# Expert outputs written to DRAM by token from the expert stage, and read back with plain transfers

### What does this kernel compute?

```python
def _L0_ffn_ref(x, Wr, br, W1, b1, g1, be1, W2, b2, g2, be2):
    E, K, D, F, EPS = 8, 2, 128, 512, 1e-05
    def _layernorm(h, g, b): ...
    xt = x.reshape(-1, D)
    p = jax.nn.softmax(xt @ Wr + br, axis=-1)
    probs, idx = jax.lax.top_k(p, K)
    probs = probs / probs.sum(axis=-1, keepdims=True)
    h = jnp.einsum('td,edf->etf', xt, W1) + b1[:, None, :]
    h = _layernorm(jax.nn.relu(h), g1, be1)
    y = jnp.einsum('etf,efd->etd', h, W2) + b2[:, None, :]
    y = _layernorm(jax.nn.relu(y), g2, be2)
    gate = (jax.nn.one_hot(idx, E, dtype=x.dtype) * probs[..., None]).sum(axis=1)
    return jnp.einsum('te,etd->td', gate, y).reshape(B, S, D)

x = x + 0.5 * _L0_ffn_ref(_layernorm(x), ...)   # first and third layer
x = x + _L0_attn_ref(_layernorm(x), ...)        # second layer, the gated unit
```

### What was edited?

The rows that are sent to the experts carry two more columns, the token's number and its first expert, in 132 columns instead of 128. In the expert stage VectorE works out each slot's target row from them (first or second expert of which token; slots without a token go to rows behind), and POOL sends the unit's output there with 4 indirect DMAs, into `y2`, two blocks in token order. The store by SyncE and the gathers by POOL in the phases behind are gone: SyncE loads each group with two plain transfers. To go with it, the last layer norm's weight is multiplied in on VectorE, its scale on ScalarE, only its bias is added on POOL, and both scales of a unit are made in one pair of POOL instructions of twice the width. The last two units' bias is added on VectorE.

```diff
@@ -354,6 +356,8 @@
     dve.tensor_reduce(p.row[:, :, tiles_g], p.rt_t[:], AX.X, ALU.add).then_inc(p.route_row.sem, 1)
     dve.wait_ge(p.route_row.sem, p.route_row.at(4 * g + 3))
     dve.sem_inc(p.dve_passed.sem, 1)
+    dve.tensor_copy(p.xn[:, par, :, D], p.token[:, tiles_g])
+    dve.tensor_copy(p.xn[:, par, :, D + 1], p.rt_i[:, :, 0])
     dve.tensor_copy(p.send_row[:, par], p.row[:, :, tiles_g]).then_inc(p.route_row.sem, 1)
     dve.wait_ge(p.route_cnt.sem, p.route_cnt.at(2 * g + 1))
     dve.tensor_tensor(p.counts[:], p.counts[:], p.rt_c[:], ALU.add).then_inc(p.route_cnt.sem, 1)
...
@@ -427,50 +428,25 @@
     assert n[0] == NFIN
-def combine_rows_dve(dve, p):
...
-def combine_rows_pool(pool, p, g):
...
-def combine_pool(pool, p, g, taken, k):
...
-def combine_group_pool(pool, p, g, taken):
...
+def combine_load_sp(sp, p, g, taken):
+    sp.wait_ge(p.comb.sem, p.comb.at(TOP * TG * g))
     for k in range(TOP):
-        combine_pool(pool, p, g, taken, k)
-def combine_begin_pool(pool, p, taken):
+        sp.dma_start(taken[k].rearrange("p (j d) -> p j d", d=D),
+                     p.y2[k * NTOK + g * W:k * NTOK + (g + 1) * W, :].rearrange("(j p) d -> p j d", p=P))\
+          .then_inc(p.got.sem, 16)
+def combine_sp(sp, p, taken):
     for par in range(2):
-        pool.wait_ge(p.ystored[par].sem, p.ystored[par].at(0))
-    combine_group_pool(pool, p, 0, taken)
+        sp.wait_ge(p.ystored[par].sem, p.ystored[par].at(0))
+    for g in range(NG):
+        combine_load_sp(sp, p, g, taken)
 def combine_dve(dve, p, g, taken, ks=range(TOP)):
-    dve.wait_ge(p.got.sem, p.got.at(16 * TOP * TG * (g + 1)))
+    dve.wait_ge(p.got.sem, p.got.at(16 * TOP * (g + 1)))
     for k in ks:
         dve.wait_ge(p.comb.sem, p.comb.at(TG * (TOP * g + k)))
...
@@ -495,46 +471,23 @@
             sp.wait_ge(sent.sem, sent.at(8 * TOP * NT))
         sp.wait_ge(p.zeroed.sem, p.zeroed.at(16 * E))
     else:
-        sp.wait_ge(p.xt.sem, p.xt.at(k - 1))
+        sp.wait_ge(p.xld.sem, p.xld.at(k - 1))
     for j, row in enumerate(rows):
         sp.dma_start(p.slots[:, par, j, :], p.xs[bass.ds(row, P), :]).then_inc(p.loaded[par].sem, 16)
-def tiles_store_sp(sp, p, k, par):
...
 def moe_sp(sp, p):
     zero_rows_sp(sp, p)
     sp.wait_ge(p.fin.sem, p.fin.at(NFIN))
-    for k in range(STORE_LAG):
-        tiles_load_sp(sp, p, k, k % 2, k < 2)
-    with sp.Fori(STORE_LAG // 2, UNITS // 2) as i:
+    for k in range(2):
+        tiles_load_sp(sp, p, k, k, True)
+    with sp.Fori(1, UNITS // 2) as i:
         for m in range(2):
             tiles_load_sp(sp, p, 2 * i + m, m)
-            tiles_store_sp(sp, p, 2 * i + m - STORE_LAG, m)
-    for k in range(UNITS - STORE_LAG, UNITS):
-        tiles_store_sp(sp, p, k, k % 2)
...
+def moe_scale_act(act, p, k, par):
+    act.wait_ge(p.dve_c.sem, p.dve_c.at(NC * k + NC))
     for j in range(TG):
+        act.activation(p.yo[:, par, j, :], p.yo[:, par, j, :], ACT.Copy, scale=p.rs[:, 1 - par, TG + j:TG + j + 1])\
+           .then_inc(p.act_s.sem, 1)
+def moe_act_unit(act, p, k, par, ahead=True, last=False, behind=True):
+    for j in range(TG):
+        if j == TG - 1 and behind:
+            moe_scale_act(act, p, k - 3, 1 - par)
         act.wait_ge(p.hidT.sem, p.hidT.at(4 * k + j + 1))
         act.activation(p.rT[:, j % 2, :], p.bk[2 + j % 2][:], ACT.Copy).then_inc(p.act_t.sem, 1)
...
 def unit_x_low(dve, p, k, par):
     dve.wait_ge(p.xhd.sem, p.xhd.at(k + 1))
+    tiles_k = bass.ds(k * TG, TG)
+    token, first = p.slots[:, par, :, D], p.slots[:, par, :, D + 1]
+    dve.tensor_tensor(p.slot_k[:, 0], first, p.t_exw[:, bass.ds(k * TG + 1, TG)], ALU.not_equal).then_inc(p.slot_of.sem, 1)
+    dve.scalar_tensor_tensor(out=p.slot_k[:, 1], in0=first, scalar=0.0, in1=p.iota72[:, tiles_k],
+                             op0=ALU.is_lt, op1=ALU.mult).then_inc(p.slot_of.sem, 1)
+    dve.wait_ge(p.slot_of.sem, p.slot_of.at(4 * k + 2))
+    dve.scalar_tensor_tensor(out=p.slot_k[:, 2], in0=p.slot_k[:, 0], scalar=float(NTOK), in1=token,
+                             op0=ALU.mult, op1=ALU.add).then_inc(p.slot_of.sem, 1)
+    dve.wait_ge(p.slot_of.sem, p.slot_of.at(4 * k + 3))
+    dve.scalar_tensor_tensor(out=p.slot_row[:, tiles_k], in0=p.slot_k[:, 1], scalar=float(P), in1=p.slot_k[:, 2],
+                             op0=ALU.mult, op1=ALU.add).then_inc(p.slot_of.sem, 1)
     dve.tensor_tensor(p.xl[:, par, :], p.bk[6][:], f32(p.xh[:, par, :]), ALU.subtract).then_inc(p.xld.sem, 1)
...
     for j in range(TG):
-        dve.bn_aggr(p.mv2[:, par, j, :], p.st2[:, j, :]).then_inc(p.dve_b.sem, 1)
-def moe_c(dve, p, k, par):
-    dve.wait_ge(p.pl_g.sem, p.pl_g.at(NGT * k + 2))
-    y = p.y[:, par]
+        dve.bn_aggr(p.mv[:, 1 - par, TG + j, :], p.st2[:, j, :]).then_inc(p.dve_b.sem, 1)
+def moe_c(dve, p, k, par, first=False):
+    word = unit_word(dve, p, k)
+    if not first:
+        dve.wait_ge(p.pl_u.sem, p.pl_u.at(NU * (k - 1)))
+    dve.wait_ge(p.pl_s.sem, p.pl_s.at(2 * k + 4))
+    dve.sem_inc(p.dve_passed.sem, 1)
     for j in range(TG):
-        dve.tensor_scalar(y[:, j, :], y[:, j, :], p.mv2[:, par, j, 0:1], p.rs2[:, par, j:j + 1],
-                          ALU.subtract, ALU.mult).then_inc(p.dve_c.sem, 1)
-def moe_dve_unit(dve, p, k, par, ahead=True):
+        dve.scalar_tensor_tensor(out=p.yo[:, par, j, :], in0=p.y[:, par, j, :], scalar=p.mv[:, 1 - par, TG + j, 0:1],
+                                 in1=p.g2b[:, bass.ds(expert_of(word, j + 1) * D, D)],
+                                 op0=ALU.subtract, op1=ALU.mult).then_inc(p.dve_c.sem, 1)
+def moe_last_dve(dve, p, k, par):
+    word = unit_word(dve, p, k)
+    dve.wait_ge(p.dve_c.sem, p.dve_c.at(NC * k + NC))
+    dve.wait_ge(p.ystored[par].sem, p.ystored[par].at(32 * (k - par)))
+    for j in range(TG):
+        dve.scalar_tensor_tensor(out=p.yb[:, par, j, :], in0=p.yo[:, par, j, :], scalar=p.rs[:, 1 - par, TG + j:TG + j + 1],
+                                 in1=p.be2b[:, bass.ds(expert_of(word, j + 1) * D, D)],
+                                 op0=ALU.mult, op1=ALU.add).then_inc(p.dve_u.sem, 1)
+def moe_dve_unit(dve, p, k, par, ahead=True, first=False):
     moe_a(dve, p, k, par)
     if ahead:
         unit_x_low(dve, p, k + 2, par)
-    moe_c(dve, p, k - 2, par)
+    moe_c(dve, p, k - 2, par, first)
     moe_b(dve, p, k - 1, 1 - par)
 def moe_experts_dve(dve, p):
     for k in range(2):
         unit_x_low(dve, p, k, k)
-    combine_rows_dve(dve, p)
     moe_a(dve, p, 0, 0)
     unit_x_low(dve, p, 2, 0)
...
     moe_c(dve, p, UNITS - 2, 0)
+    moe_last_dve(dve, p, UNITS - 2, 0)
     moe_c(dve, p, UNITS - 1, 1)
-def moe_r(pool, p, k, par):
...
-def moe_g(pool, p, k, par):
...
-def moe_u(eng, p, k, par, passed, done, first=False):
...
+    moe_last_dve(dve, p, UNITS - 1, 1)
+def moe_scales(pool, p, m, par, hidden=True, out=True):
+    c = slice(0 if hidden else TG, 2 * TG if out else TG)
+    if hidden:
+        pool.wait_ge(p.dve_a.sem, p.dve_a.at(NA * m + NA))
+    if out:
+        pool.wait_ge(p.dve_b.sem, p.dve_b.at(NB * m))
+    pool.tensor_tensor(p.ve[:, c], p.mv[:, par, c, 1], p.eps8[:, c], ALU.add).then_inc(p.pl_s.sem, 1)
+    pool.wait_ge(p.pl_s.sem, p.pl_s.at(2 * m + 1))
+    pool.tensor_tensor(p.rs[:, par, c], p.ve[:, c], p.neg_half[:, c], ALU.pow).then_inc(p.pl_s.sem, 1)
+def moe_u(pool, p, k, par, first=False):
+    word = unit_word(pool, p, k)
+    pool.wait_ge(p.act_s.sem, p.act_s.at(TG * (k + 1)))
     if not first:
-        eng.wait_ge(p.ystored[par].sem, p.ystored[par].at(8 * (k - par)))
...
+        pool.wait_ge(p.ystored[par].sem, p.ystored[par].at(32 * (k - par)))
+    pool.sem_inc(p.pool_passed.sem, 1)
+    for j in range(TG):
+        pool.tensor_tensor(p.yb[:, par, j, :], p.yo[:, par, j, :], p.be2b[:, bass.ds(expert_of(word, j + 1) * D, D)],
+                           ALU.add).then_inc(p.pl_u.sem, 1)
+def moe_back(pool, p, k, par, done, n):
+    pool.wait_ge(p.slot_of.sem, p.slot_of.at(4 * k + 4))
+    pool.sem_inc(p.pool_passed.sem, 1)
+    pool.tensor_copy(p.slot_send[:, par, :], p.slot_row[:, bass.ds(k * TG, TG)]).then_inc(p.slot_to.sem, 1)
+    pool.wait_ge(p.slot_to.sem, p.slot_to.at(k + 1))
+    pool.wait_ge(done.sem, done.at(n))
+    pool.sem_inc(p.pool_passed.sem, 1)
+    for j in range(TG):
+        pool.indirect_dma_start(p.y2, bass.IndirectOffsetOnAxis(ap=p.slot_send[:, par, j:j + 1], axis=0),
+                                p.yb[:, par, j, :], None).then_inc(p.ystored[par].sem, 16)
 def moe_pool_unit(pool, p, k, par, first=False):
-    moe_r(pool, p, k, par)
-    moe_u(pool, p, k - 2, par, p.pool_passed, p.pl_u, first)
-    moe_g(pool, p, k - 1, 1 - par)
+    moe_u(pool, p, k - 3, 1 - par, first)
+    moe_back(pool, p, k - 3, 1 - par, p.pl_u, NU * (k - 2))
+    moe_scales(pool, p, k, par)
 def moe_experts_pool(pool, p):
-    moe_r(pool, p, 0, 0)
...
+    moe_scales(pool, p, 0, 0, out=False)
+    moe_scales(pool, p, 1, 1)
+    moe_scales(pool, p, 2, 0)
+    for k in range(3, 6):
```

(118 more changed lines are left out.)

78 lines of the change are left out of this document (14 added, 64 removed).

### Where does the old version spend its time?

How to read it: one execution, slowest core, us unless ns; L and a number is a source line. 1 busy time by engine, 2 the same in 40 slices (tenths; PEclk the granted TensorE clock), 3 DMA queues, 4 the chain that set the end, 5 groups by cost and what they waited for, 6 DMA issues and landing times.

```text
span 2110.8 us, 38449 instructions
## 1 busy us (share of the span) xinstructions
PE 1813.6 (86%) x10812; PEld 1379.7 (65%) x10813; DVE 1239.8 (59%) x4206; ACT 689.7 (33%) x1279; POOL 584.9 (28%) x946
## 2 busy tenths in 40 slices
PE   3758994899844699299999969999999998999998
PEld 2547992555533699289988955555555555988987
DVE  2555885555545588566666555665655652556654
ACT  0114551222200355122232214444444442232222
POOL 2652675566257366532211010000000000000000
PEclk9758996999855799699999969999999998999999
DMA  5111212000001121100000000000000000000001
GB/s 200 38 43 51 60 50 93 25 20 21 3 29 45 57 60 55 55 21 12 19 11 11 1 0 1 1 0 0 0 0 0 0 0 1 1 0 0 0 1 41
DMA packets 61796, 54.18 MB, mean 26 GB/s; under 512 B 8579, under 2 KB 55044, under 8 KB 61189
## 3 DMA queue, kind: packets, MB, share of 16 engines
q1 hardware_dynamic: 52070, 34.20, 5.3%
q0 software_dynamic: 8192, 16.79, 2.7%
q10 hardware_dynamic: 1440, 2.10, 0.3%
HBM read 31.56 MB, written 21.50 MB: 25 GB/s over the span
## 4 chain that ended last, share of the span: by engine, by line
PE 70%; POOL 10%; DVE 8%; issue 8%; DMA 2%; SPq 1%; POOLq 1%; ACT 1%; DVEq 1%; ACTq 0%
PE bk L1007 14%; PE bk L1664 10%; PE bk L582 6%; PE bk L990 5%; PE bk L992 5%; PE bk L991 5%; POOL xs L368 4%; PE bk L1652 3%; PE bk L575 3%; PE bk L1639 2%; PE bk L1590 2%; PE bk L564 2%; PE bk L565 2%; PE bk L566 2%; DMA sb_X<-x 1%
## 5 line engine op out<-in xcount | busy, mean ns | idle before, releaser
L1007 PEld LDWEIGHTS bk<-sb_wd,sb_sc 128*128 128x128 f32 (+1 forms) x2688 | 333.0, 192 | 23.2 <-DVE sb_X L1106 3.6
L1007 PE MATMUL bk<-sb_wd,sb_sc 128*128 128x128 f32 (+1 forms) x2688 | 336.7, 275 | 0.0
L1092 DVE TENSOR_TENSOR sb_sc<-sb_sb_,bk 128x512 f32<-128x512 f32 x224 | 152.2, 684 | 230.4 <-PE bk L992 220.2
L112 POOL TENSOR_TENSOR sb_ln_ve<-sb_ln_mv,sb_eps 128x2 f32<-128x2 f32 (+1 forms) x48 | 9.4, 195 | 998.9 <-DVE sb_ln_mv L104 998.9
L1046 ACT ACTIVATE sb_sb_<-bk 128x512 f32<-128x512 f32 x224 | 133.8, 598 | 444.8 <-PE bk L992 442.0
L1918 DVE TENSOR_REDUCE sb_sc<-bk 128x2 f32<-128x512 f32 x256 | 164.6, 688 | 157.0 <-PE bk L1639 153.0
L1664 PE MATMUL bk<-sb_sa,sb_sb_ 128*32 128x256 f32 x1024 | 249.1, 387 | 0.7 <-ACT sb_sc L1813 0.7
L1826 ACT ACTIVATE sb_sa<-bk 128x512 f32<-128x512 f32 x256 | 151.1, 597 | 185.0 <-PE bk L1652 184.9
L1106 DVE SCALAR_TENSOR_TENSOR sb_X<-bk,sb_gate,sb_X 128x128 f32 (+1 forms) x576 | 161.4, 342 | 4.2 <-PE bk L1007 1.8
L582 PE MATMUL bk<-sb_w2c,sb_sb_ 128*128 x1152 | 152.2, 275 | 0.0
L368 POOL DMA_INDIRECT xs<-sb_xn,sb_send_row x128 | 128.7, 1006 | 80.3 <-DVE sb_send_row L357 44.0
(11 more groups left out here) (284 smaller groups left out, 3427.4 us busy)
## 6 DMA issues: line engine op xcount, KB each, us to landing
sb_sc<-xs SPq DMA_DIRECT2D x144, 64.0 KB, 1.9
ys<-sb_sc SPq DMA_DIRECT2D x36, 256.0 KB, 2.3
xs<-sb_xn,sb_send_row POOLq DMA_INDIRECT x128, 2.2
out<-sb_X SPq DMA_DIRECT2D x1, 2048.0 KB, 8.7
sb_sa<-w SPq DMA_DIRECT2D x1, 1792.0 KB, 14.2
sb_sc<-w SPq DMA_DIRECT2D x1, 1792.0 KB, 17.5
sb_sa<-w_gu SPq DMA_DIRECT2D x1, 1760.0 KB, 6.8
xs<-sb_zeros SPq DMA_DIRECT2D x24, 64.0 KB, 1.6
```

The costliest lines, as they stand in the source:

```text
L1007: ins = pe.matmul(bank[:, j * P:(j + 1) * P], p.hT[0:m, c % HRING, j * P:(j + 1) * P], p.wd[0:m, q * D:(q + 1) * D], start=(c == FIRST[e] ...
L1092: dve.tensor_tensor(p.hT[0:m, c % HRING, :], p.sg[0:m, c % 2, :], p.bk[2 + c % 2][0:m, :], ALU.mult)\
```

### How long did it take before?

| | us |
|---|---|
| median of 3 runs (range) | 2130.17 (2128.75 to 2130.4) |
| the profiled execution, its own time | 2112.62 |
| its span | 2110.8 |
| busy PE / DVE / ACT / POOL | 1813.6 / 1239.8 / 689.7 / 584.9 |
| the chain that ended last: PE / POOL / DVE / issue | 70% / 10% / 8% / 8% of the span |

### What did the forecast say?

TensorE was taken to bound the expert stage before, and POOL's 9.9 us unit to outlast its 8.7 us after. The terms 36 - 12 - 8 + 2 = 18 us slower gave 2147 us, range 2098 to 2190 us.

### What happened to the run time?

Change in run time: +4.2%.

The changed kernel takes 2218.61 us (median of 4 runs, 2210.85 to 2219.1), against 2129.46 us (2123.49 to 2130.4) for the kernel before in the same comparison: a ratio of 1.0416, 95% interval 1.0386 to 1.0446, about 89 us slower. The forecast was 2147 us, 2098 to 2190 us.

The account below looks back on a forecast made before the run.

Parts of the forecast that it names:

- POOL's last scatters take the place of the gathers there: Ahead of the first group, in both phases behind the expert stages: POOL's last scatters replace the gathers, costing nothing.
- POOL's unit at 9.9 us: Expert stage: POOL's work a unit grows from 7.1 to 9.9 us, longer than TensorE's 8.7 us.
- took VectorE to wait for POOL: Expert stage: nothing absorbs POOL's longer unit, since VectorE waits for POOL's scales and buffers and TensorE for VectorE.
- 1.0 us a unit, 36 us over 36 units: Both expert stages of 18 units: some gaps may overlap, so 1.0 of 1.2 us a unit counts, 36 us slower.
- 12 for the second group's gathers: Gated unit: the second group's eight gathers, 10 us and a landing, stand on the path; removing them gives 12 us back.
- 8 in steady state: Gated unit: POOL loses 8 x 1.25 us a pair of elements; with TensorE busy 180.24 of 196 us, 8 us count.
- Routing's 2 us: Routing: two small added copies a group on VectorE cost about 2 us.
- The rival case: Scatters fit inside the expert unit, gated unit gains 16 us with the 12 us: about 2102 us; chance of faster 0.33.

### Why was the prediction wrong: the right direction, a fifth of the size?

The forecast was 18 us slower; the kernel is 89 us slower. **The main cause is the four indirect DMAs a unit that POOL now issues inside the expert stage.** With plain stores in their place, and all else of the change kept, the kernel took 2135.4 us, a ratio of 1.0086 to the kernel before instead of 1.0416: 3.3% or about 70 us hang on them. They act in two ways. The sizes below are read from one trace of each kernel.

- **At the ends of the two stages: about 38 us, of which POOL's time makes about 31.** The forecast said that POOL's last scatters take the place of the gathers there, so nothing changes. That step failed. POOL sends the scatters of the last three units from 375.7 to 392.1 us, when TensorE has nothing left to do, and the next phase starts only at 398.7 us. The time from the last matmul to the first sum is 49.8 us, against 30.7 us with plain stores and 30.8 us before; in the second stage, to the SwiGLU phase's first scale, 49.7 us, against 30.7 and 34.4 us. The gathers that went had been hidden in large part: behind the first stage, in the kernel before, the weight preparation on TensorE and VectorE ended only 0.75 us ahead of them. With POOL kept busy by powers that nobody reads, and no indirect DMA, the ends were 46.5 and 46.3 us.
- **Inside the units: about 35 us.** The forecast had POOL's unit at 9.9 us, over TensorE's 8.7, and took 1.0 us a unit for it. POOL's own chain did come to 9.6 us. But with powers in the scatters' place, which made POOL's chain 8.9 us a unit, the first stage's units took 176.0 us, against 175.0 us with plain stores alone; with the scatters 193.6. Gathers in their place, which write nothing to DRAM, gave 197.5. So most of POOL's time is free there, as VectorE's work, the second cause below, had already brought the unit to 9.8 us. Two things stand out. One is the 0.7 us a unit by which the scatters' chain on POOL is longer than the powers': in the second stage's units POOL's scatters, power and additions hold 22% of the chain of waits (7% in the first stage's), and with the powers under 4%. The other is that TensorE's signals come late while the indirect DMAs run: one matmul ended at 234.06 us, and the relu that waits for it started at 236.20 on an idle ScalarE, where with POOL kept busy by powers it was 0.15 us behind. ScalarE's scale, and with it POOL's addition, wait behind such a relu. How the 35 us divide between the two is not shown, nor by what mechanism the signals become late. That the 35 us are near the forecast's 36 is luck: its sum started from a unit of 8.7 us, which the change no longer had.

**The second cause was given no term: VectorE's added work.** The forecast took VectorE to wait for POOL, and priced none of its new instructions in the stage. Even with the scatters out, the stages' units took 175.0 and 175.7 us against 156.7 and 155.9 before, 38 us in all, and the chain of waits runs through VectorE, where it had run through TensorE. VectorE was busy for 123 of 155 us before, and a unit added 0.8 us of slot arithmetic and about 1 us for the last norm's weight, more than the 0.9 us that its waits had been. With the slot arithmetic taken out as well, the units fell to 164.3 and 164.4 us: 22 of the 38 us, by the spans of the two stages, are these four tiny instructions. The other 16 us, in what else was moved between the engines, were not taken apart. With the scatters in, the same cut gave back 4.7 and 2.5 us only: the two causes overlap, and their sizes hold in the order in which they were taken out.

So the step "1.0 us a unit, 36 us over 36 units" fell short: the units grew by 37 and 36 us, 73 in all, about half by VectorE's work and half by what the indirect DMAs bring.

**The gain in the gated unit was there, but smaller, and in part another:** 20 us were forecast (12 for the second group's gathers, 8 in steady state), and the span from the first sum to the next mixture fell by 12.3 us, from 232.7 to 220.4. Both terms were too large. The layer norm's scale of the third element, the first that needs the second group, came 23.6 us behind the first sum instead of 26.6: 3.0 us, not 12. From there to POOL's last work 4.8 us more were gained, not 8; in steady state POOL's busy time fell from 102.5 to 54.8 us and the stretch from 196 to 194 us, with TensorE busy for 181, so POOL did not set the pace there. The last 4.4 us lie at the phase's end, which the forecast had no term for: POOL's closing drain (the instruction at a phase's end by which an engine reports that it has finished) ended 5.3 us behind POOL's last work before, and 0.07 us behind it without the gathers. The chains of waits at that end (start, us, what), before and after:

```profile
578.62 6.76 POOLq L63
```

```profile
627.32 0.74 POOLq L63
```

**Routing's 2 us** can't be read off: the second routing takes 117 to 118 us in some executions and about 125 to 126 us in others, also without any scatter in the expert stage, and 117.1 us in the trace of before. With the same two added copies and plain stores it took 117.8 us, so they cost under 1 us there. The three traces with the long value are those in which VectorE's signals come late in that stage, five or six of them by 0.2 to 1.3 us, and three of TensorE's by up to 1.9 us; in the other five at most one signal is late. That the late signals make the long value was not tried.

The rival case, that the scatters fit inside the unit and the kernel gains, needed VectorE's chain as short as before, signals on time, and 28 us from the gated unit; none of the three held. A slip without weight: the forecast's 18 us on top of 2130 us are 2148 us, not 2147.

### What carries over to other kernels?

Price added work on every engine in a stage that one engine fills, not only on the engine that gets most of it: VectorE had 0.9 us of waiting to give in an 8.7 us unit, and instructions of 0.16 us each used it up. Ask where the last units' work of a moved step goes: inside a loop it may be free, but behind the last unit it stands alone on the path, here 16 us for three units' work. And don't judge an indirect DMA by its issuing engine's time alone: put plain work in its place, as long as the DMAs with all gaps between them, and see whether the rest of the loop slows down as well. Here that work was 0.7 us a unit too short, which left a question open.

### What did the runs show of the hardware?

In the changed kernel's expert stages, while POOL's indirect DMAs run, scatters and gathers alike, TensorE's semaphore signals come late: at least 59 of the 216 recorded in the first stage's units, by 1.5 us on average; with plain stores by SyncE or with POOL busy on powers none of 231. It is no rule for every indirect DMA: in the trace of the kernel before, which issues 256 of them in routing and for its gathers, none of the 252 of TensorE's signals within 4 us of one's start is late. What makes the difference is open. The Trainium skill says in "SBUF — State Buffer", section "SBUF: two separate sides", that a DMA can't be slowed by a compute operation, and the other way round; the trace agrees for the instructions themselves (a relu of 128x512 takes 0.60 us with the scatters running, 0.59 to 0.60 without), and the loss lies between them.

The last scatter of POOL ends at 392.07 us in the trace, and the semaphore that counts its landing is full at 393.34 us, 1.3 us later. The Trainium skill says in "Perfetto Trace Analysis", section "DMA Instruction — SWDGE (GPSIMD)", that the end shown for such a DMA is that of writing its descriptors, not of moving the data; the trace agrees. The phase's end is released by POOL's drain only at 398.7 us, 6.6 us behind the scatter. That is mostly not the landing: in the kernel before, the same drain ends 5.3 us behind an addition of POOL. In the traces of all eight kernels the drain ends 5.3 us behind POOL's last work in a phase in which POOL issued indirect DMAs, 6.6 us where the last work was one, and under 0.1 us in the phases without.
